# Two linear layers of a graph network: products of f32r parts become products of scaled f16 parts

## The chip, the cores and the metric

The kernel runs on 1 core of one Trainium2 chip. The metric is the device time of one launch in microseconds (us); lower is better. The engines are PE (matrix products; PEld is its loading of weights), DVE (vector), ACT (activation functions), POOL (GpSimd) and SP (issues transfers).

## What is computed

Cut to what matters from the reference (3125 nodes, 50000 edges, 256 features; N below is 3125):

```python
h = relu(layernorm(x)); x = x + relu((segment_sum(h[src], dst) + h) @ W0)
h = relu(layernorm(x)); h = (1 + eps) * h + segment_sum(h[src], dst)
h = elu(bn(h @ W1 + b1, g1, beta1))      #  256 ->  512, layer 1
h = elu(bn(h @ W2 + b2, g2, beta2))      #  512 -> 1024, layer 2
h = elu(bn(h @ W3 + b3, g3, beta3))      # 1024 ->  512, layer 3
return x + h @ W4 + b4                   #  512 ->  256, layer 4
# bn: over the N nodes, per channel, g * (h - mean) / sqrt(var + 1e-5) + beta
```

## The kernel before

The program has these stages. Up to about 300 us it builds the edge counts as a matrix `counts` in f16 and does the first graph layer. From 305 to 471 us it aggregates for the second graph layer (`aggregate1`, f16 products, L1189) and runs layer 1 (`linear1`, L1336). From 477 us on come layers 2 and 3 (`product`, L1381), and from about 752 us layer 4 (`out_chunk`, L1431).

Layers 2 and 3 keep the channels on the partitions and the nodes in the free dimension, 7 chunks of 448 nodes (`DC` = 6 full ones and a last one). A channel block of 128 is one k. Layer 2 has 4 input blocks and 8 output blocks, layer 3 has 8 and 4. Every pair of blocks takes three matmuls, high weight by high activation, high by low, and low by high, all in f32r: 96 matmuls for a chunk in either layer, 1344 in all. Layer 2 goes through a chunk in two passes of 4 output blocks (`low`, `high`), 48 matmuls each. `dense_end` goes through the last chunk output block by output block, so that each block's batch norm can start as soon as it is complete.

Around PE, for each block of a chunk: ACT computes exp and relu of the normalized value (L746, L747), DVE joins them into `t_buf` (L1055, one more than elu), subtracts 1 and rounds into `act_hi` (L1069), and writes the rest into `act_lo` (L1071). `act_hi` and `act_lo` have 4 slots in turn; a slot is free when PE has counted up `act_used`. Results leave PSUM through ACT (`z_store`, L755, with the bias), and DVE takes their statistics (`z_stats`, L1028).

The weights: SP loads W2 when 5 of the 7 chunks are aggregated (L418) and W3 after the last one (L421). POOL then splits each block of 128 rows into a rounded copy (L533) and the rest (L535); for W2 in four blocks of 1024 columns, for W3 in eight of 512. POOL works strictly in order: split of W2, batch norm constants of layer 1 (`scale_shift`, L547 to L554), split of W3, constants of layers 2 and 3. DVE in the aggregation stage does `u_half` (L917, L919; the parts of an aggregate for layer 1) and the statistics of layer 1 in one loop. In that loop PE does, for each chunk c, aggregate 0 of c+1, layer 1 of c, aggregate 1 of c+1.

Layer 4 works node tile by node tile, 128 nodes each, k outermost: for the last chunk 4 tiles (3 full and one of 53 rows of output) by 4 k. DVE adds the residual to each tile (`add_x1`, L1108), and SP stores the 3 full tiles together (L448) and the last 53 rows (L450).

Of the kernel before, what the change touches and what calls it, by code (L numbers as in the profile page):

```python
# [3 lines left out]


def gnn_two_layer_program(nc, x, src, dst, W0, eps, W1, b1, g1, be1, W2, b2, g2, be2, W3, b3, g3, be3, W4, b4, out):
# [29 lines left out]
    P = 128  # L36
# [36 lines left out]
    EXTRA = 3  # L73
    UNSPLIT = 2.0 ** -11
# [23 lines left out]
    with ctx:  # L98
# [26 lines left out]
        table = sb(ctx, "table", [P, 8], f32)  # L125
        scale = sb(ctx, "scale", [P, 2], f32)
# [61 lines left out]
        hi_w = {2: weights[:, 0:K1, 0:H2], 3: sb(dense, "w3_hi", [P, K2, H3], f32r)}  # L188
        lo_w = {2: weights[:, K1:2 * K1, 0:H2], 3: weights[:, 0:K2, H2:H2 + H3]}
        t_buf = sb(dense, "t_buf", [P, 2, DW], f32)  # L190
        dense.close()

        raw = ExitStack()
        sb(raw, "activations_in_counts_", [P, W2_ROW, AW32], f32)
        weights_raw = sb(raw, "weights_in_counts_", [P, 2 * K1, AW32], f32)
        raw_w = {2: weights_raw[:, K1:2 * K1, 0:H2], 3: weights_raw[:, 0:K2, H2:H2 + H3]}
        raw.close()
# [11 lines left out]

        base_dram = nc.dram_tensor("base_dram", (1, TILES + ET), f32, kind="Internal").ap()  # L210
# [9 lines left out]
        xs = c32[:, :, XC:XC + D]  # L220
        O = WIN
# [67 lines left out]
        x1b_done = sem("x1b_done")  # L289
        w1_in, w2_in, w3_in, w4_in = sem("w1_in"), sem("w2_in"), sem("w3_in"), sem("w4_in")  # L290
# [15 lines left out]
        x1_in = [sem("x1_in0"), sem("x1_in1")]  # L306
        o_done, o_sent = sem("o_done"), [sem("o_sent0"), sem("o_sent1")]
# [31 lines left out]
        def _(sp):  # L339
# [116 lines left out]
        def _(pool):  # L456
# [80 lines left out]
            pool.wait_ge(w2_in, 16)  # L537
# [22 lines left out]
            pool.wait_ge(w3_in, 16)  # L560
# [10 lines left out]
        def _(act):  # L571
# [177 lines left out]
            def z_store(l, c, ms, bank):  # L749
                for m in ms:  # L750
# [4 lines left out]
                    act.activation(z(m, c), two(ps[bank + m][:, 0:DW]), ACT.Identity, bias=bias[l][:, m:m + 1]).then_inc(z_out[l], 1)  # L755
# [13 lines left out]
            HALF = K2 // 2  # L769
            with act.Fori(0, DC) as c:  # L770
# [3 lines left out]
            last_store(2, 0)  # L774

# [15 lines left out]
        def _(dve):  # L791
# [248 lines left out]

            u_half(0, 0)
            u_half(1, 0)
            with dve.Fori(1, DC + 1) as c:
                u_half(0, c)
                z_stats(1, c - 1, range(K1), K1)
                u_half(1, c)
# [449 lines left out]
```

## Time and profile before

| | |
|---|---|
| median of 3 runs | 809.16 us (807.82 to 810.34) |
| profiled execution | 809.0 us |
| its span, first to last instruction | 807.2 us, mean granted clock 0.990 |
| PE busy | 752.8 us, 93% of the span |
| DVE, ACT, POOL busy | 62%, 55%, 21% |
| chain that ended last | PE 71%, DVE 10%, the rest of the engines and transfers 3% each or less, 7% "issue" |
| L1381, the products of layers 2 and 3 | 33% of the span on that chain |

How to read it: the busy share is an average over stages with different limits. "Chain" is the work that ended last, followed back from the last instruction to whatever released it. Matmuls are pipelined and their ends are modelled, so the mean ns of one matmul is longer than the distance from one start to the next; that distance, here called the pitch, is the length of a stretch without gaps divided by its matmuls. "Granted clock" is TensorE's clock as a share of 2.4 GHz.

### The profile page before, as it was taken

What the parts mean: (1) busy time and instruction counts of PE and PEld (TensorE: products, weight loads), DVE (VectorE), ACT (ScalarE), POOL (GpSimd) and SP (SyncE); (2) the same over time, 40 slices, a digit from 0 to 9 for tenths busy, and PEclk for the clock granted to TensorE, in tenths of its full rate; (3) what the DMA queues carried; (4) which work ended last, traced back from release to release, by engine and by line L of the source; (5) the groups of instructions that cost most, each with busy time, mean ns of one, the idle gap of its engine ahead of it and who ended that gap; (6) DMA issues with size and microseconds to landing.
All of it is one profiled execution on the core that took longest, in us unless ns stands there. A gap on an engine that the chain in (4) does not pass through costs nothing.

```text
span 807.2 us, 16882 instructions
## 1 busy us (share of the span) xinstructions
PE 752.8 (93%) x4834; PEld 599.5 (74%) x4834; DVE 496.9 (62%) x1306; ACT 439.9 (55%) x879; POOL 166.6 (21%) x289
## 2 busy tenths in 40 slices
PE   3977999899899998999999979999999999999797
PEld 2744877677677874666556659999999999999685
DVE  6688999899799321211122155655577777777684
ACT  3878889788688420111001145555565866665792
POOL 5500144334244221000006032500017000000400
PEclk9999999999999999999999989999999999999999
DMA  7000011111111422000020020000000100000053
GB/s 203 8 16 1 22 42 41 41 46 53 40 39 40 134 72 83 1 1 1 0 104 0 0 104 1 0 0 0 0 1 1 46 1 0 26 1 2 0 159 114
DMA packets 33109, 29.12 MB, mean 36 GB/s; under 512 B 8377, under 2 KB 31066, under 8 KB 33052
## 3 DMA queue, kind: packets, MB, share of 16 engines
q1 hardware_dynamic: 27766, 23.16, 9.3%
q10 hardware_dynamic: 5286, 5.30, 2.0%
q8 instruction: 24, 0.39, 0.2%
q14 instruction: 33, 0.27, 0.1%
HBM read 18.95 MB, written 9.49 MB: 35 GB/s over the span
## 4 chain that ended last, share of the span: by engine, by line
PE 71%; DVE 10%; issue 7%; POOL 3%; ACT 3%; DMA 2%; ACTq 1%; DVEq 1%; SPq 0%; POOLq 0%
PE ps L1381 33%; PE ps L1189 15%; PE ps L1431 5%; PE ps L1195 5%; PE ps L1336 4%; DVE oh_key L932 4%; PE ps L1162 3%; PE ps L1284 3%; DVE oh_b L926 1%; POOL ln_tmp L513 1%; DVE oh_carry L929 1%; PE ps L1218 1%; ACT counts L662 1%; DMA feat_dram<-hl 1%; DVE ln_st L898 1%
## 5 line engine op out<-in xcount | busy, mean ns | idle before, releaser
L1381 PE MATMUL ps<-act_hi,weights_in_counts 128*128 128x448 f32 x672 | 210.1, 367 | 6.0 <-issue 6.0
L662 ACT ACTIVATE counts<-ps 128x350 f32 x392 | 163.6, 492 | 26.8 <-PE ps L1287 10.2
L1195 PE MATMUL ps<-feat,counts 128*128 128x256 f16 (+1 forms) x1250 | 164.4, 273 | 1.8 <-DVE feat L848 0.9
L1381 PEld LDWEIGHTS ps<-act_hi,weights_in_counts 128*128 128x128 f32 x672 | 127.1, 189 | 16.5 <-issue 6.3
L1189 PE MATMUL ps<-counts,feat 128*128 (+1 forms) x700 | 134.8, 353 | 2.1 <-DMA feat<-feat_dram 1.1
L1195 PEld LDWEIGHTS ps<-feat,counts 128*128 (+2 forms) x1250 | 110.3, 98 | 22.1 <-issue 2.7
L1189 PEld LDWEIGHTS ps<-counts,feat 128*128 128x128 f16 x700 | 67.6, 98 | 65.3 <-issue 2.4
L746 ACT ACTIVATE e_buf<-counts,bn_shift,bn_scale 128x448 f32 (+1 forms) x112 | 84.7, 757 | 55.2 <-DVE t_buf L1055 37.3
L1284 PE MATMUL ps<-oh_key,oh_b 128*128 128x350 f16 x392 | 95.4, 314 | 16.5 <-ACT counts L662 13.4
L932 DVE TENSOR_SCALAR oh_key<-iota_key,t_key 128x350 f16<-128x350 f16 x392 | 102.7, 327 | 0.0
L738 ACT ACTIVATE counts<-ps,bias 128x448 f32 x28 | 17.7, 634 | 154.6 <-PE ps L1336 154.6
L917 DVE TENSOR_SCALAR u_hi<-ps 128x448 fp32r<-128x448 f32 x14 | 8.7, 624 | 136.5 <-PE ps L1336 83.5
L755 ACT ACTIVATE counts<-ps,bias 128x448 f32 (+1 forms) x84 | 49.9, 630 | 64.0 <-PE ps L1381 63.9
L747 ACT ACTIVATE r_buf<-counts,bn_shift,bn_scale 128x448 f32 (+1 forms) x112 | 83.8, 748 | 0.0
L1055 DVE SCALAR_TENSOR_TENSOR t_buf<-e_buf,r_buf 128x448 f32<-128x448 f32 x112 | 70.3, 627 | 19.7 <-ACT r_buf L747 19.3
L1381 PE MATMUL ps<-act_lo,weights_in_counts 128*128 128x448 f32 x224 | 82.3, 367 | 0.0
L1381 PE MATMUL ps<-act_hi,w_hi 128*128 128x448 f32 x224 | 82.0, 366 | 0.0
L1381 PE MATMUL ps<-act_lo,w_hi 128*128 128x448 f32 x224 | 81.8, 365 | 0.0
L1028 DVE BATCH_NORM_STATS2 stats<-counts x96 | 54.2, 617 | 30.5 <-ACT counts L755 30.5
L926 DVE TENSOR_TENSOR oh_b<-iota_b,t_b 128x512 f16<-128x512 f16 x98 | 67.8, 692 | 8.0 <-PE ps L1287 6.6
L1287 PE MATMUL ps<-oh_carry,oh_b 128*128 128x25 f16 x392 | 71.0, 187 | 0.9 <-issue 0.9
L1284 PEld LDWEIGHTS ps<-oh_key,oh_b 128*128 128x128 f16 x392 | 38.5, 98 | 40.7 <-ACT counts L662 14.8
(154 smaller groups left out, 933.2 us busy)
## 6 DMA issues: line engine op xcount, KB each, us to landing
weights_in_counts_<-in_L_gnn_W_dram SPq DMA_DIRECT2D x2, 2048.0 KB, 7.8
counts<-in_x_dram ACTq DMA_DIRECT2D x4, 768.0 KB, 9.1
xt<-in_x_dram SPq DMA_DIRECT2D x24, 128.0 KB
x_dram<-xt SPq DMA_DIRECT2D x24, 128.0 KB, 1.7
feat_dram<-hl SPq DMA_DIRECT2D x23, 128.0 KB, 1.9
last_rows<-x_dram SPq DMA_DIRECT2D x4, 384.0 KB, 3.4
last_rows<-x_dram SPq DMA_DIRECT2D x3, 512.0 KB, 4.6
out_dram<-last_rows SPq DMA_DIRECT2D x4, 384.0 KB
```

The lines of the kernel that those rows point to most:

```text
L662: act.activation(counts[:, :, bass.ds(first, WIN)], ps[t % BANKS][:, 0:KEYS].rearrange("p (a w) -> p a w", w=WIN), ACT.Copy).then_inc(wind ...
L746: act.activation(two(e_buf[:, k % 2, :]), z(k, c), ACT.Exp, bias=bn_shift[:, k:k + 1], scale=bn_scale[:, k:k + 1])
L747: act.activation(two(r_buf[:, k % 2, :]), z(k, c), ACT.Relu, bias=bn_shift[:, k:k + 1], scale=bn_scale[:, k:k + 1]).then_inc(er[l], 1)
L926: dve.tensor_tensor(oh_b[:, t0:t0 + 4, :], iota_b[:, :].unsqueeze(1).to_broadcast([P, 4, P]), t_b[:, bass.ds(i * RING + t0, 4)].unsqueeze( ...
L932: dve.tensor_scalar(oh_key[:, t, :], iota_key[:, :], t_key[:, bass.ds(i * RING + t, 1)], None, ALU.is_equal).then_inc(ready, 1)
L1028: dve.bn_stats(stats[:, m, bass.ds(c, 1), :], z(m, c)).then_inc(stat_done[l], 1)
L1055: dve.scalar_tensor_tensor(t_buf[:, k % 2, :], e_buf[:, k % 2, :], 1.0, r_buf[:, k % 2, :], op0=ALU.min, op1=ALU.add).then_inc(er_used[l], 1)
L1189: pe.matmul(ps[6 + f][:, 0:w], feat1[:, s, part * D + f * P:part * D + (f + 1) * P], flat_counts[:, bass.ds(s * AW + col, w)], start=(s == ...
L1195: pe.matmul(ps[6 + b][0:w, 0:D], flat_counts[:, bass.ds(s * AW + tile * P, w)], feat[:, s, part * D:(part + 1) * D], start=(s == 0 and par ...
L1284: pe.matmul(ps[t % BANKS][:, 0:KEYS], oh_b[:, slot, :], oh_key[:, slot, :], start=False, stop=True, skip_group_check=True)
L1287: ins = pe.matmul(ps[(t + 2) % BANKS][:, 0:KEYS:WIN], oh_b[:, slot, :], oh_carry[:, slot, :], start=True, stop=False, skip_group_check=True)
L1381: ins = pe.matmul(ps[bank + m][:, 0:DW], wt[l][:, k, cols], a[:, slot, :], start=(start and n == 0), stop=(stop and n == 2))
```

## The change

Layers 2 and 3 hold the parts in f16 instead of f32r. Three matmuls a pair of blocks remain. So that f16's range holds, powers of two scale the values:
- `input_scale` (DVE): from gamma and beta of the layer before, a bound on each input channel's size, and from it `in_scale` per channel; it is multiplied into the activations, and its inverse, `w_scale`, into the weights. Two times 7 small operations, right after the first `u_half`.
- `weight_top` and `spread_max`: DVE takes the largest absolute value of each row of the loaded W (4 reductions of 1024 for W2, 8 of 512 for W3) and of these over the blocks; SP writes the 128 values to DRAM, waits, and reads them back broadcast to all partitions.
- `weight_scale` (DVE): the maximum over the partitions, two factors from it by integer operations on the exponent, `out_scale`, and `w_scale` times the common factor.
- POOL multiplies each weight block by its scale in place before the two operations of the split: three passes in place of two.
- ACT's `z_store` multiplies by `out_scale`. ACT waits once for it per layer.
- The ELU step writes `t_buf` times `in_scale`, without the subtraction of 1, which adds a constant per output channel that the batch norm behind it takes out.
- DVE's two loops are written out for the iterations that hold the new steps.

Besides, `out_end` does layer 4's last chunk tile by tile (k innermost), DVE's additions wait for each tile, and SP stores 2 tiles, then 1, then the last rows.

```diff
-        weights = sb(dense, "weights_in_counts", [P, 2 * K1, AW32], f32r)
-        act_hi = sb(dense, "act_hi", [P, SLOTS + EXTRA, DW], f32r)
-        act_lo = sb(dense, "act_lo", [P, SLOTS + EXTRA, DW], f32r)
+        act_hi = sb(dense, "act_hi", [P, SLOTS + EXTRA, DW], f16)
+        act_lo = sb(dense, "act_lo", [P, SLOTS + EXTRA, DW], f16)
+        w3_hi = sb(dense, "w3_hi", [P, K2, H3], f16)
+        w3_lo = sb(dense, "w3_lo", [P, K2, H3], f16)
+        hi_w = {2: counts[:, W2_ROW:W2_ROW + K1, 0:H2], 3: w3_hi}
+        lo_w = {2: counts[:, W2_ROW:W2_ROW + K1, H2:2 * H2], 3: w3_lo}
...
+            def spread_max(l):
+                sp.wait_ge(wmax_ready[l], 1)
+                sp.dma_start(wmax_dram[l - 2, :].rearrange("(p j) -> p j", j=1), wtop[:, 0:1]).then_inc(wmax_out[l], 16)
+                sp.wait_ge(wmax_out[l], 16)
+                sp.dma_start(wmax_row[l], wmax_dram[l - 2, :].partition_broadcast(P)).then_inc(wrow_in[l], 16)
             sp.wait_ge(agg[1], 2 * W2_CHUNKS)
             sp.dma_start(raw_w[2], W2.rearrange("(k p) n -> p k n", p=P)).then_inc(w2_in, 16)
+            spread_max(2)
             sp.wait_ge(agg[1], 2 * (DC + 1))
             sp.dma_start(raw_w[3], W3.rearrange("(k p) n -> p k n", p=P)).then_inc(w3_in, 16)
+            spread_max(3)
...
             def split_weights(l, k):
+                pool.tensor_scalar(raw_w[l][:, k, :], raw_w[l][:, k, :], w_scale[l][:, k:k + 1], None, ALU.mult).then_inc(w_scaled[l], 1)
+                pool.wait_ge(w_scaled[l], k + 1)
                 pool.tensor_copy(hi_w[l][:, k, :], raw_w[l][:, k, :]).then_inc(w_hi[l], 1)
...
+            def weight_top(l, w_in):
+                K = KL[l]
+                dve.wait_ge(w_in, 16)
+                for k in range(K):
+                    mark(dve.tensor_reduce(wmax[:, k:k + 1], raw_w[l][:, k, :], AX.X, ALU.max, apply_absolute_value=True))
+                sync()
+                done(dve.tensor_tensor(wmax[:, 0:K], wmax[:, 0:K], w_scale[l][:, :], ALU.mult))
+                dve.tensor_reduce(wtop[:, 0:1], wmax[:, 0:K], AX.X, ALU.max).then_inc(wmax_ready[l], 1)
+            def weight_scale(l):
+                dve.wait_ge(wrow_in[l], 16)
+                done(dve.tensor_reduce(wtop[:, 1:2], wmax_row[l], AX.X, ALU.max))
...
+            for c in range(W2_CHUNKS, DC + 1):
+                u_half(0, c)
+                z_stats(1, c - 1, range(K1), K1)
+                if c == W2_CHUNKS:
+                    weight_top(2, w2_in)
+                    weight_scale(2)
                 u_half(1, c)
...
-                        dve.tensor_scalar(hi, t_buf[:, k % 2, :], -1.0, None, ALU.add).then_inc(hi_ready[l], 1)
+                        dve.tensor_scalar(hi, t_buf[:, k % 2, :], in_scale[l][:, k:k + 1], None, ALU.mult).then_inc(hi_ready[l], 1)
...
+            second_chunk(0)
+            weight_top(3, w3_in)
+            second_chunk(1)
+            weight_scale(3)
+            with dve.Fori(2, DC) as c:
+                second_chunk(c)
...
+            def out_end():
+                for t in range(QT):
+                    pe.wait_ge(o_done, PAIR * (DC // 2) + t + 1)
+                    p, at = TW if t == QT - 1 else P, t * P
+                    for k in range(K3):
+                        if t == 0:
+                            pe.wait_ge(act_ready[4], K3 * DC + k + 1)
+                        ins = pe.matmul(ps[4 + t][0:p, 0:D], act_in[:, k, at:at + p], w4[:, k, :], start=(k == 0), stop=(k == K3 - 1))
+                    ins.then_inc(end_done, 1)
-            out_chunk(DC // 2, 0, QT, rows=TW)
+            out_end()
```

DVE in the aggregation stage, at chunk 5. Before, this is the body of a loop (a row shows line, operation, output and input; the ISA and REGISTER_ALU rows are the loop's waits):

```order
L1028 BN_STATS stats<-counts 128x6
L916 REGISTER_ALU
L917 TENSOR_SCALAR u_hi<-ps7 128x448
L919 SCALAR_TENSOR_TENSOR u_lo<-ps7,u_hi 128x448
L1043 REGISTER_ALU
L1043 COMPARE_AND_BRANCH
```

And after, where `w0` holds the small scale tiles:

```order
L1051 BN_STATS stats<-counts 128x6 x4
L1081 TENSOR_REDUCE w0<-counts 128x1 x4
L1083 TENSOR_TENSOR w0<-w0 128x4
L1084 TENSOR_REDUCE w0<-w0 128x1
L1089 TENSOR_REDUCE w0<-w0 128x1
L1090 TENSOR_SCALAR w0<-w0 128x1
L1091 TENSOR_SCALAR w0<-w0 128x1
L1092 TENSOR_SCALAR w0<-w0 128x1
L1093 TENSOR_SCALAR w0<-w0 128x1
L1095 TENSOR_SCALAR w0<-w0 128x4
L940 TENSOR_SCALAR u_hi<-ps7 128x448
L942 SCALAR_TENSOR_TENSOR u_lo<-ps7,u_hi 128x448
```

Between the statistics and `u_half(1, 5)` stand 12 operations now, and between L1084 and L1089 the round trip through DRAM.

PE at the end of layer 4, before (ps4 to ps7 are the PSUM banks of the four tiles; the four rows come four times):

```order
L1468 COMPARE_AND_BRANCH
L1431 MATMUL ps4<-counts,last_rows 128x256
L1431 MATMUL ps5<-counts,last_rows 128x256
L1431 MATMUL ps6<-counts,last_rows 128x256
L1431 MATMUL ps7<-counts,last_rows 64x256
```

And after:

```order
L1558 COMPARE_AND_BRANCH
L1524 MATMUL ps4<-counts,last_rows 128x256 x4
L1524 MATMUL ps5<-counts,last_rows 128x256 x4
L1524 MATMUL ps6<-counts,last_rows 128x256 x4
L1524 MATMUL ps7<-counts,last_rows 64x256 x4
```

The same 16 matmuls stand there, each tile's four together.

## Rows read from the trace of the kernel before

**Rows 1.** The page, part 4: the chain by line.
```profile
PE ps L1381 33%; PE ps L1189 15%; PE ps L1431 5%; PE ps L1195 5%; PE ps L1336 4%; DVE oh_key L932 4%; PE ps L1162 3%; PE ps L1284 3%; DVE oh_b L926 1%; POOL ln_tmp L513 1%; DVE oh_carry L929 1%; PE ps L1218 1%; ACT counts L662 1%; DMA feat_
```

**Rows 2.** The chain in order of time; columns: start us, us, what.
```profile
406.11 9.47 PE ps L1189 x50
...
451.34 4.94 PE ps L1336 x24
...
477.38 269.57 PE ps L1381 x1320
```

**Rows 3.** Windows, line L1381 alone: PE busy (count), weight loads.
```profile
481.00:747.00 266.00, 266.00 (x1313) 246.19 (x1312) 1.00 0.02 6
```

**Rows 4.** Windows, all engines, the first 3 us of layer 2.
```profile
477.40:480.40 3.00, 3.00 (x8) 2.70 (x9) 1.74 (x4) 1.41 (x2) 2.63 (x7) 0.50 0.00 0
```

**Rows 5.** Groups, DVE, 640 to 735 us: busy us, mean ns, idle before.
```profile
L1055 DVE SCALAR_TENSOR_TENSOR t_buf<-e_buf,r_buf 128x448 f32<-128x448 f32 x39 | 24.1, 619 | 0.0
L1069 DVE TENSOR_SCALAR act_hi<-t_buf 128x448 fp32r<-128x448 f32 x40 | 15.7, 394 | 23.6 <-PE ps L1381 23.2
L1071 DVE SCALAR_TENSOR_TENSOR act_lo<-t_buf,act_hi 128x448 fp32r<-128x448 f32 x39 | 24.4, 626 | 1.3
L1028 DVE BATCH_NORM_STATS2 stats<-counts x20 | 11.0, 617 | 0.0
```

**Rows 6.** Groups by line, ACT, 640 to 735 us.
```profile
L746 ACT ACTIVATE e_buf<-counts,bn_shift,bn_scale 128x448 f32 x24 | 18.3, 763 | 18.7 <-DVE t_buf L1055 18.6
```

**Rows 7.** Timeline of DVE near 440 us: start us, us, what.
```profile
432.57 2.19 DVE L1028 BATCH_NORM_STATS2 stats<-counts  x4
...
441.33 0.62 DVE L917 TENSOR_SCALAR u_hi<-ps 128x448 fp32r<-128x448 f32 x1 [6.56 <-PE ps L1218]
```

**Rows 8.** DMA issues of the whole span: median us to landing.
```profile
x_dram<-xt SPq DMA_DIRECT2D x1, 64.0 KB, 2.0
...
b4row<-in_L_gnn_b_dram SPq DMA_DIRECT2D x1, 128.0 KB, 3.4
```

**Rows 9.** Waits of SP's queue.
```profile
SPq L354 <- DMA base_dram<-counts: 4.1, 1, 4.1
```

**Rows 10.** Timeline of DVE in the first 16 us.
```profile
8.60 0.68 DVE L818 TENSOR_REDUCE lohi<-counts 98x4 f32<-98x512 f32 x1
...
11.45 0.14 DVE L831 TENSOR_SCALAR range_i<-range_i 1x1 int32<-1x1 int32 x1
```

**Rows 11.** Timeline of POOL, the split of W2 and what follows it.
```profile
423.74 1.04 POOL L533 CAST weights_in_counts<-weights_in_counts_ 128x1024 fp32r<-128x1024 f32 x1 [111.95 <-DMA weights_in_counts_<-in_L_gnn_W_dram]
424.85 2.36 POOL L535 TENSOR_TENSOR weights_in_counts<-weights_in_counts_,weights_in_counts 128x1024 fp32r<-128x1024 f32 x1
...
471.63 0.24 POOL L547 TENSOR_SCALAR bn_var<-bn_mv 128x1 f32<-128x1 f32 x1 [34.13 <-DVE bn_mv L1037]
```

**Rows 12.** Groups by line, POOL, whole span.
```profile
L494 POOL TENSOR_SCALAR counts<-counts,ln_tmp 128x256 f32<-128x256 f32 x8 | 4.3, 554 | 0.3
```

**Rows 13.** Timeline of DVE in layer 2, POOL splitting W3 beside it.
```profile
507.39 2.45 DVE L1028 BATCH_NORM_STATS2 stats<-counts  x4 [5.31 <-ACT counts L755]
...
512.00 1.60 DVE L1071 SCALAR_TENSOR_TENSOR act_lo<-t_buf,act_hi 128x448 fp32r<-128x448 f32 x1
```

**Rows 14.** Timelines of ACT and DVE where layer 3 begins.
```profile
615.21 0.63 ACT L755 ACTIVATE counts<-ps,bias 128x448 f32<-128x448 f32 x1 [1.80 <-PE ps L1381]
...
627.71 0.62 DVE L1071 SCALAR_TENSOR_TENSOR act_lo<-t_buf,act_hi 128x448 fp32r<-128x448 f32 x1
```

**Rows 15.** Timeline of SP's queue at the end.
```profile
801.24 0.38 SPq L448 DMA_DIRECT2D out_dram<-last_rows  x1
801.80 0.26 SPq L450 DMA_DIRECT2D out_dram<-last_rows  x1
```

**Rows 16.** Windows after the last matmul: last two columns DMA share, GB/s.
```profile
802.00:803.00 1.00, 0.00 (x0) 0.00 (x0) 0.00 (x0) 0.00 (x0) 0.00 (x0) 1.00 0.85 289
805.00:806.00 1.00, 0.00 (x0) 0.00 (x0) 0.00 (x0) 0.00 (x0) 0.00 (x0) 0.50 0.07 25
```

More of the change, by code:

```diff
@@ L3 @@
 from contextlib import ExitStack
+import itertools
+import math
 def gnn_two_layer_program(nc, x, src, dst, W0, eps, W1, b1, g1, be1, W2, b2, g2, be2, W3, b3, g3, be3, W4, b4, out):
@@ L182, in gnn_two_layer_program @@
         sb(dense, "activations_in_counts", [P, W2_ROW, AW32], f32)
[L183 to L185 removed]
+        sb(dense, "weights_in_counts", [P, 2 * K1, AW32], f32)
+        act_hi = sb(dense, "act_hi", [P, SLOTS + EXTRA, DW], f16)
+        act_lo = sb(dense, "act_lo", [P, SLOTS + EXTRA, DW], f16)
         e_buf = sb(dense, "e_buf", [P, 2, DW], f32)
         r_buf = sb(dense, "r_buf", [P, 2, DW], f32)
[L188 to L189 removed]
         t_buf = sb(dense, "t_buf", [P, 2, DW], f32)
+        w3_hi = sb(dense, "w3_hi", [P, K2, H3], f16)
+        w3_lo = sb(dense, "w3_lo", [P, K2, H3], f16)
         dense.close()
[L193 to L197, printed above, removed]
         last = ExitStack()
@@ L208, in gnn_two_layer_program @@
         ps = [ctx.enter_context(nc.psum_tensor(f"ps{i}", [P, CW], f32)) for i in range(8)]
+        wmax_dram = nc.dram_tensor("wmax_dram", (2, P), f32, kind="Internal").ap()
         base_dram = nc.dram_tensor("base_dram", (1, TILES + ET), f32, kind="Internal").ap()
@@ L220, in gnn_two_layer_program @@
         xs = c32[:, :, XC:XC + D]
+        hi_w = {2: counts[:, W2_ROW:W2_ROW + K1, 0:H2], 3: w3_hi}
+        lo_w = {2: counts[:, W2_ROW:W2_ROW + K1, H2:2 * H2], 3: w3_lo}
+        raw_w = {2: c32[:, W2_ROW + K1:W2_ROW + 2 * K1, 0:H2], 3: c32[:, W2_ROW:W2_ROW + K2, H2:H2 + H3]}
+        small, after = w0[:, 0, :], itertools.accumulate((0, K2, K2, K2, 4, K1, K2, K1, K2, 1, 1))
+        ab_g, ab_b, wmax, wtop, in2, in3, ws2, ws3, out2, out3 = (small[:, a:b] for a, b in itertools.pairwise(after))
+        in_scale, w_scale, out_scale = {2: in2, 3: in3}, {2: ws2, 3: ws3}, {2: out2, 3: out3}
+        wmax_row = {l: w0[:, 1, (l - 2) * P:(l - 1) * P] for l in (2, 3)}
         O = WIN
@@ L289, in gnn_two_layer_program @@
         x1b_done = sem("x1b_done")
+        wmax_ready, wmax_out, wrow_in, wscale_ready, w_scaled = ({l: sem(f"{n}{l}") for l in (2, 3)} for n in ("wmax_ready", "wmax_out", "wrow_in", "wscale_ready", "w_scaled"))
         w1_in, w2_in, w3_in, w4_in = sem("w1_in"), sem("w2_in"), sem("w3_in"), sem("w4_in")
@@ L754, in z_store @@
                         wait_apart(act, prod[l], (MOUT[l] - 1) * c + m + 1)
-                    act.activation(z(m, c), two(ps[bank + m][:, 0:DW]), ACT.Identity, bias=bias[l][:, m:m + 1]).then_inc(z_out[l], 1)
+                    act.activation(z(m, c), two(ps[bank + m][:, 0:DW]), ACT.Identity, bias=bias[l][:, m:m + 1], scale=out_scale[l][:, 0:1]).then_inc(z_out[l], 1)
             def last_store(l, bank):
@@ L1041, in _ @@
             u_half(0, 0)
             u_half(1, 0)
-            with dve.Fori(1, DC + 1) as c:
+            dve.wait_ge(consts_in, 16 * 9)
+            input_scale(2)
+            input_scale(3)
+            with dve.Fori(1, W2_CHUNKS) as c:
                 u_half(0, c)
                 z_stats(1, c - 1, range(K1), K1)
+                u_half(1, c)
+            for c in range(W2_CHUNKS, DC + 1):
[4 more added lines that the diff above has]
+                    weight_scale(2)
@@ L1086, in _, with second_chunk @@
             elu(2, 0, range(K1))
-            with dve.Fori(0, DC) as c:
+            def second_chunk(c):
                 z_stats(2, c, range(HALF), 8)
@@ L1117, in _ @@
             add_x1(DC // 2 - 1, 1, QT)
-            add_x1(DC // 2, 0, QT, rows=TW)
+            dve.wait_ge(x1_in[0], 16 * (DC // 2) + 32)
+            dve.wait_ge(o_sent[0], 16 * (DC // 2) + 16)
+            for t in range(QT):
+                p = TW if t == QT - 1 else P
+                dve.wait_ge(end_done, t + 1)
+                dve.tensor_tensor(ot[0:p, 0, t, :], ps[4 + t][0:p, 0:D], x1t[0:p, 0, t, :], ALU.add).then_inc(o_done, 1)
         @block.tensor
@@ L1435, in out_chunk @@
                             ins.then_inc(prod[4], 1)
+            def out_end():
+                for t in range(QT):
+                    pe.wait_ge(o_done, PAIR * (DC // 2) + t + 1)
[5 more added lines that the diff above has]
+                    ins.then_inc(end_done, 1)
             for l in (2, 3, 4):
```

35 lines of the change are left out of this document (29 added, 6 removed).

## The prediction

> **What bounds the kernel now.** I read the chain that ended last before the busy shares. One line holds 33% of it, L1381, the products of layers 2 and 3 [rows 1]. In order of time it is a single piece without a gap, 269.57 us and 1320 matmuls [rows 2]: from the first product of layer 2 to the second output block of layer 3's last chunk, PE waits for nobody. So a change to these layers is worth what it does to the pitch of a matmul, as long as nobody else becomes late. The windows give that pitch: 266.00 us for 1313 matmuls is 202.6 ns [rows 3]. Only the first 3 us differ: there the granted clock is 0.50, the 1.2 GHz level, after PE had stood idle before layer 2, and 8 matmuls take 375 ns each [rows 4].
>
> The kernel already has f16 products of the same shape, 128x128 weights loaded for every matmul and 448 columns: the aggregation, L1189. There 50 matmuls stand on the chain with 9.47 us [rows 2]: 189.4 ns.
>
> Then the neighbours in layer 3, where a chunk takes 96 x 202.6 = 19.45 us. DVE's step for one block is 619 + 394 + 626 = 1.64 us, and 4 statistics of 617 follow: 8 x 1.64 + 2.47 = 15.6 us [rows 5]. It waits for PE before `act_hi` (23.6 us in 95) and hardly elsewhere. ACT waits for DVE's `t_buf` [rows 6], which waits for PE's slots. So PE sets the pace and DVE is next.
>
> **The pitch.** Of the 1320 matmuls, 8 lie in the half-clock window, where f16 and f32r should take the same clocks; 1312 go from 202.6 to 189.4 ns: 1312 x 13.2 = 17.3 us. The last 24 matmuls of layer 3 lie behind the piece: from there to layer 4 the chain runs through ACT, POOL and DVE, and I count them at nothing. I take the aggregation's pitch whole since operand types, shape and one weight load per matmul are the same.
>
> **DVE in layers 2 and 3.** A chunk of PE becomes 96 x 189.4 = 18.2 us against DVE's 15.6. The new `act_hi` has a per-partition scalar and f16 out; no row shows that form on f32. The bounds are 394 ns (L1069 now) and 626 (L1071, which reads two tensors) [rows 5]. At the upper one a chunk is 8 x 1.87 + 2.47 = 17.4 us, still below 18.2. I take 394, as it stays an operation with one tensor input in SBUF. The Trainium skill ("VectorE: DVE Perf Modes", What auto-detection actually checks) has the two-port mode, two results per cycle, depend on one source and SBUF on both sides, not on 16-bit types; by it too the operation stays at 394, and no run here shows the new form yet. Either way the cost on the path is nothing. ACT's `z_store` gets a scale operand in place of 1.0: nothing, ACT waits 18.7 us in 95 [rows 6].
>
> **Preparing W2.** This is the place where the change adds a wait: DVE sits in front of `u_half(1, 5)` until the maxima have been through DRAM. Its statistics end at 432.57 + 2.19 = 434.8 us [rows 7], and W2 has been there since 423.7, when POOL starts on it [rows 11]. Four reductions over 1024: a 512 one takes 0.68 [rows 10], so 0.68 to 1.36 each; I take 1.2, near the double, 4.8 us (2.7 to 5.4). Nine small operations at 0.14 [rows 10], up to twice that with their waits: 2.0 (1.3 to 2.6). Two transfers one after the other: a quiet 64 KB store lands after 2.0, a broadcast to all partitions after 3.4 [rows 8], and under load SP waited 4.1 for a tiny store [rows 9]; 5.4 (4.0 to 8.2). The sum ends at 447.0 (442.8 to 451.0). Behind it are queued the two operations of `u_half`, 0.62 each [rows 7]; PE needs them when it begins layer 1 of chunk 5 at 451.34 [rows 2], since two aggregations come first. Cover 3.1 us; at the upper bound PE waits 0.9 us.
>
> POOL then starts at 447.0 instead of 423.7, with three passes a block. Cast 1.04 and subtraction 2.36 [rows 11]; the multiplication lies between the cast's 1.04 and four times the 256-wide one, 4 x 0.554 = 2.2 [rows 12]; I take 1.6. Four blocks at 5.0 plus 0.3 for the gaps are 21 us: done at 468 (461 to 475). POOL is needed at 471.63 for the batch norm of layer 1 [rows 11], which is on the path to layer 2's first product. So it is covered by 3.6 us, and at the upper end 3 us late. Cost taken: nothing; 3 us go into the range.
>
> **Preparing W3.** DVE does 8 reductions of 512, 8 x 0.68 + 0.4 = 5.8 us, after chunk 0, where it idles 5.31 us [rows 13] (about 4.7 with faster chunks): it comes to the next statistics 1.1 us late. They start when PE begins a half chunk of 48 x 0.189 = 9.1 us, and the first product of the next chunk needs 2.2 us of statistics and one step of 1.64 by then: 5 us spare. SP's second round trip passes only the residual loads, which wait for layer 2's end. POOL's eight extra passes sit before 600 us, when nobody waits for it. They do sit beside DVE: while POOL split W3, `act_lo` took 1.60 in place of 0.63 [rows 13, 5]. The Trainium skill ("GPSIMD Engine Reference", 1. Specifications) says that POOL shares its SBUF interfaces with VectorE, in contention with two-port and two-input operations, which is the ELU step; the trace agrees, and by the rule more passes mean more slow steps. With all steps of a chunk at 2.5 times (1.60 / 0.63) the first step comes after 2.2 + 4.1 = 6.3 of 9.1 us, so this costs PE nothing either.
>
> **Where layer 3 begins** the batch norm chain races PE: block 8 is ready at 627.71 + 0.62 = 628.3; PE needs it 7 x 12 matmuls after about 615.2 [rows 14], at 632.2. With f16 these 84 matmuls are 1.1 us shorter, and so are the 84 that end layer 2, which POOL's chain need not follow: 3.9 - 2.2 = 1.7 us spare. Nothing, barely.
>
> **The end.** PE's 16 matmuls and the last addition stay where they are, and so does the last store, issued at 801.80 [rows 15]. But of the 384 KB issued at 801.24 just ahead of it, 256 KB go out when two tiles are done. At the 289 GB/s shown [rows 16] that is 0.9 us less in front of the last 53 rows, which trickle at 25 GB/s with a share of 0.07 of the engines. I take 0.9; bounds 0 (if the last store waits for nobody) and 384 / 289 = 1.3.
>
> **The sum.** 809.0 (profiled execution, 0.2 below the median, ignored) - 17.3 - 0.9 = 790.8 us.
>
> **Rivals.**
> 1. *W2 comes late.* POOL's end passes 471.6, or DVE's wait passes PE's cover. For it: both covers are 3 us, and the new operations are not in the trace. Against it: it takes the upper bounds of several terms together. At those, 0.9 + 3 = 3.9 us back: 794.7.
> 2. *Some of the pitch is not had in layer 3*: the spare 1.7 us where it begins are gone, or DVE's chunk with its waits exceeds 18.2 us. At DVE's bound a chunk stays as long as now and layer 3 keeps none of its 648 x 0.0132 = 8.6 us: 799.4.
> 3. *The change doesn't do what it says*: the pitch is set by the accumulation in PSUM or by the order of loads and stays at 202.6. Against it stands the aggregation, which also accumulates. Then only the end is gained: 808.1.
> 4. *Slower.* The ELU step in its new form costs what it cost beside POOL, all the time. It decides in layer 3, from the point where 8 steps and the statistics exceed 18.2 us, 1.97 us a step. At 2.6 a chunk is 23.3 us, and 7 of them against 19.45 lose 27 us, with layer 2's 8.7 and the end gained: 826. Against it: 1.64 today, with the same operations but for a scalar operand.
>
> **How the numbers follow.** Forecast 0.73, rival 1 0.13, rival 2 0.08, rival 3 0.03, rival 4 0.03. A measurement of this kernel tells 0.3%, 2.4 us, from no change: rival 3 is "same", 4 "slower", the rest faster: 0.94, 0.03, 0.03. The three runs spread by 1.3 us either way. The low end is the forecast with the end at its bound and that spread: 790.8 - 0.4 - 1.3 = 789.1, which I round to 789. The high end takes in rival 1 and the spread: 794.7 + 1.3 = 796. What is left out is rival 2's upper part, 3 and 4, about 0.14.
>
> **What would show it.** L1381's pitch at 189 to 190 ns in one unbroken piece of about 252 us; DVE's `act_hi` near 0.39 us and its wait for PE still there in layer 3; `u_half(1, 5)` done before layer 1 of chunk 5, and no wait of PE there; POOL through with W2 before 471 us; the time from the last matmul to the end 1 us shorter. It would be wrong if PE showed gaps in layers 2 and 3, if POOL's first batch norm operation followed a weight pass directly, or if the pitch stood above 195 ns.

## The result and the profile after

| | before | after |
|---|---|---|
| median of four runs (lowest to highest), us | 809.01 (807.82 to 810.34) | 795.36 (793.30 to 796.80) |
| ratio to before, with 95% interval | 1 | 0.9826 (0.9810 to 0.9843) |
| profiled execution; its span, us | 809.0; 807.2 | 796.4; 794.6 |

Faster by 13.7 us, 1.7%; the forecast was 790.8. The time is inside the range, but on the ground of the first rival: W2 came late. The page's chain by line first (part 4), then the chain in order of time (start us, us, what):

```profile
PE ps L1460 31%; PE ps L1268 12%; PE ps L1274 5%; PE ps L1510 4%; DVE oh_key L955 4%; PE ps L1363 4%; PE ps L1241 3%; PE ps L1415 3%; POOL counts L552 1%; DMA feat_dram<-hl 1%; DVE oh_b L949 1%; POOL counts L556 1%; POOL ln_tmp L532 1%; ACT counts L683 1%; DMA wmax_dram<-w 1%
```

```profile
305.70 8.50 PE ps L1268 x44
...
426.80 5.02 PE ps L1415 x24
...
435.24 4.51 DVE w L1081 x4
440.15 7.49 DMA wmax_dram<-w
447.66 4.39 DMA w<-wmax_dram
453.30 2.87 POOL counts L552
...
477.96 5.66 issue
483.62 247.61 PE ps L1460 x1296
...
749.10 33.60 PE ps L1510 x150
782.71 7.07 PE ps L1524 x32
```

L1460, the products of layers 2 and 3 (L1381 before), has 31% in place of 33% [rows 1]. In [rows 2] the stretch from 406 us on was PE's alone but for the batch norm. Now the chain leaves PE after 431 us, runs through DVE's maxima (L1081), two transfers and twelve passes of POOL (L552 is the multiplication, L556 the subtraction), and comes back to PE at 483.62 instead of 477.38 us. From there the products are again one piece. Windows of that line (columns: PE busy and count, granted clock, DMA share, GB/s):

```profile
487.00:731.00 244.00, 244.00 (x1288) 1.00 0.02 7
```

244.00 us for 1288 matmuls are 189.4 ns, against 202.6 in [rows 3], at the same granted clock of 1.00.

To see where the 12.6 us of span came from I cut both executions at five marks: the first aggregation, the first product of layer 2, the first matmul of layer 4, the start of its steady part, its last matmul. The chain gives four of them, PE's timeline the third (in brackets: idle before, and what ended it), here of the changed kernel and of the kernel before:

```profile
740.47 1.53 PE L1510 MATMUL ps<-counts,last_rows 128*128 128x256 f32 x6 [0.17 <-issue]
```

```profile
751.65 1.46 PE L1431 MATMUL ps<-counts,last_rows 128*128 128x256 f32 x6
```

The chain of the kernel before, its first and last mark (the second stands in [rows 2]):

```profile
305.03 8.50 PE ps L1189 x44
...
760.57 40.77 PE ps L1431 x182
```

| stretch, us | before | after | difference |
|---|---|---|---|
| start to first aggregation | 305.03 | 305.70 | +0.67 |
| to the first product of layer 2 | 172.35 | 177.92 | +5.57 |
| products of layers 2 and 3 | 274.27 | 256.85 | -17.42 |
| to the steady part of layer 4 | 8.92 | 8.63 | -0.29 |
| steady part of layer 4 | 40.77 | 40.68 | -0.09 |
| last matmul to the end | 5.86 | 4.82 | -1.04 |
| sum | 807.2 | 794.6 | -12.60 |

The pitch and the end came as forecast; the second row was not forecast. The first, 0.67, lies in code that the change does not touch: in the kernels below that mark is at 303.0 to 305.9 us.

What the 5.57 us are made of stands in the timelines. PE, at layer 1 of chunk 5, the first matmul and the ninth:

```profile
454.51 0.73 PE L1415 MATMUL ps<-u_hi,w_hi 128*128 128x448 f32 x1 [2.59 <-DVE u_lo L942]
...
457.61 0.37 PE L1415 MATMUL ps<-u_hi,w_lo 128*128 128x448 f32 x1
```

The granted clock meanwhile, in a window over all engines (third column from the end):

```profile
454.50:457.50 3.00, 2.99 (x8) 2.70 (x9) 0.00 (x0) 0.19 (x1) 2.85 (x3) 0.50 0.00 0
```

PE waits 2.59 us for `u_lo`, and then eight matmuls take 3.10 us instead of 8 x 0.206 = 1.65, at a granted clock of 0.50, the 1.2 GHz level; with the rest of the block it is 1.47 us more. DVE at the same place:

```profile
435.16 4.58 DVE L1081 TENSOR_REDUCE w<-counts 128x1 f32<-128x1024 f32 x4
...
439.97 0.16 DVE L1084 TENSOR_REDUCE w<-w 128x1 f32<-128x4 f32 x1
452.07 0.29 DVE L1089 TENSOR_REDUCE w<-w 128x1 f32<-128x128 f32 x1 [11.95 <-DMA w<-wmax_dram]
...
453.09 0.62 DVE L940 TENSOR_SCALAR u_hi<-ps 128x448 fp32r<-128x448 f32 x1
```

POOL, its first block and the first operation of the batch norm:

```profile
453.30 2.86 POOL L552 TENSOR_SCALAR counts<-counts,w 128x1024 f32<-128x1024 f32 x1 [140.38 <-DVE w L1095]
456.22 1.04 POOL L554 CAST counts<-counts 128x1024 f16<-128x1024 f32 x1
457.35 2.15 POOL L556 TENSOR_TENSOR counts<-counts 128x1024 f16<-128x1024 f32 x1
...
478.04 0.24 POOL L568 TENSOR_SCALAR bn_var<-bn_mv 128x1 f32<-128x1 f32 x1
```

DVE is through with the maxima at 440.1 and then stands for 11.95 us, with `u_half(1, 5)` (L940) queued behind. POOL starts at 453.30 and works without a gap; `bn_var` of layer 1 (L568) has no idle time in front of it, it follows the last weight pass. In [rows 11] it stood 34.13 us idle there and started at 471.63. With PE's 2.59 + 1.47 and the 0.67 from the start it would have started at 476.4; POOL is 1.7 us late on top. 4.06 + 1.7 is 5.7, of which the rest of the way (from the start of `bn_var` to the first product 5.58 us for 5.75) gives 0.2 back.

### The profile page after: what moved, and what is told of

The parts are those of the page before. It is cut to its first block, busy times and chain, and to the rows that moved or that the text cites. A ratio compares the mean times of both kernels' runs of the same rounds, so it can differ in the third digit from the quotient of the medians.

```text
span 794.6 us, 16879 instructions
## 1 busy us (share of the span) xinstructions
PE 737.8 (93%) x4834; PEld 480.7 (60%) x4834; DVE 521.4 (66%) x1348; ACT 444.3 (56%) x879; POOL 189.6 (24%) x301
## 4 chain that ended last, share of the span: by engine, by line
PE 66%; DVE 11%; issue 7%; POOL 6%; DMA 4%; ACT 3%; DVEq 1%; ACTq 1%; SPq 0%; POOLq 0%
PE ps L1460 31%; PE ps L1268 12%; PE ps L1274 5%; PE ps L1510 4%; DVE oh_key L955 4%; PE ps L1363 4%; PE ps L1241 3%; PE ps L1415 3%; POOL counts L552 1%; DMA feat_dram<-hl 1%; DVE oh_b L949 1%; POOL counts L556 1%; POOL ln_tmp L532 1%; ACT counts L683 1%; DMA wmax_dram<-w 1%
## 5 line engine op out<-in xcount | busy, mean ns | idle before, releaser
L1460 PE MATMUL ps<-act_hi,counts 128*128 128x448 f16 x448 | 123.2, 357 | 7.5 <-issue 7.5
L1363 PE MATMUL ps<-oh_key,oh_b 128*128 128x350 f16 x392 | 96.7, 317 | 15.9 <-ACT counts L683 13.3
L940 DVE TENSOR_SCALAR u_hi<-ps 128x448 fp32r<-128x448 f32 x14 | 8.7, 623 | 120.6 <-PE ps L1415 74.1
L776 ACT ACTIVATE counts<-ps,bias,w 128x448 f32 (+1 forms) x84 | 54.5, 718 | 51.0 <-PE ps L1460 51.0
L1460 PE MATMUL ps<-act_lo,counts 128*128 128x448 f16 x224 | 79.8, 356 | 0.0
L1460 PE MATMUL ps<-act_hi,w_hi 128*128 128x448 f16 x224 | 78.9, 352 | 0.0
L1460 PE MATMUL ps<-act_lo,w_hi 128*128 128x448 f16 x224 | 78.9, 352 | 0.0
L1460 PE MATMUL ps<-act_hi,w_lo 128*128 128x448 f16 x224 | 78.9, 352 | 0.0
L1460 PEld LDWEIGHTS ps<-act_hi,counts 128*128 128x128 f16 x448 | 44.2, 99 | 49.9 <-issue 9.7
L552 POOL TENSOR_SCALAR counts<-counts,w 128x512 f32<-128x512 f32 (+1 forms) x12 | 25.8, 2146 | 178.6 <-DVE w L1095 178.6
```

The lines of the kernel that those rows point to most:

```text
L1363: pe.matmul(ps[t % BANKS][:, 0:KEYS], oh_b[:, slot, :], oh_key[:, slot, :], start=False, stop=True, skip_group_check=True)
L1460: ins = pe.matmul(ps[bank + m][:, 0:DW], wt[l][:, k, cols], a[:, slot, :], start=(start and n == 0), stop=(stop and n == 2))
```

## The experiments

**The maxima of W2 one place earlier.** DVE idles between `u_half(1, 4)` and `u_half(0, 5)`, and W2 arrives there (the maxima begin at 423.98 in this kernel). Only the call moves:

```diff
+            weight_top(2, w2_in)
             for c in range(W2_CHUNKS, DC + 1):
                 u_half(0, c)
                 z_stats(1, c - 1, range(K1), K1)
                 if c == W2_CHUNKS:
-                    weight_top(2, w2_in)
                     weight_scale(2)
                 u_half(1, c)
```

> The changed kernel with one call moved: DVE takes the maxima of W2 right after u_half(1, 4), where it idles from 418.1 to 431.9 us, and still waits for the spread maximum at the old place. Theory A, W2's preparation is the whole loss: the reductions then end near 428.7, the write (7.5 us) and the broadcast (4.4 us) near 440.9, POOL's four blocks (24.7 us) run from about 442 to 467, ahead of the 471.6 us at which the batch norm of layer 1 asks for POOL; PE has no gap before layer 1 of chunk 5; the first product of layer 2 comes 5.6 us earlier than in the changed kernel, near 478.0 us, and the median falls from 795.4 to 789.8 us. Theory B, the late first product belongs to the seam between layer 1 and layer 2 itself or to something else of the change: it stays near 483, and the median above 793.

Measured 789.96 us (788.53 to 793.25, five runs), ratio 0.9766 (0.9743 to 0.9790). It went as theory A had it. The timeline of SP's queue:

```profile
428.99 0.34 SPq L428 DMA_DIRECT2D wmax_dram<-w  x1
436.45 0.33 SPq L430 DMA_DIRECT2D w<-wmax_dram  x1
```

POOL's first pass and its first operation of the batch norm:

```profile
441.73 2.86 POOL L552 TENSOR_SCALAR counts<-counts,w 128x1024 f32<-128x1024 f32 x1 [130.05 <-DVE w L1095]
...
471.87 0.24 POOL L568 TENSOR_SCALAR bn_var<-bn_mv 128x1 f32<-128x1 f32 x1 [5.51 <-DVE bn_mv L1060]
```

The chain:

```profile
477.76 248.04 PE ps L1460 x1296
```

The round trip is as long as before (7.5 us from the first issue to the second, 5.3 more to POOL's first pass), but it starts at 428.99. POOL now idles 5.51 us before the batch norm and waits for DVE's `bn_mv` there, as before the change. From the first aggregation to the first product it is 172.51 us, against 172.35 and 177.92. So W2's preparation is the whole of the second row, and the kernel is as fast as the prediction had it with all covers holding. It beats both kernels.

**DVE's wait behind `u_half(1, 5)`.** Two waits were in the way, PE's and POOL's; this kernel takes away the first alone.

```diff
                 if c == W2_CHUNKS:
                     weight_top(2, w2_in)
-                    weight_scale(2)
                 u_half(1, c)
+                if c == W2_CHUNKS:
+                    weight_scale(2)
```

> The changed kernel with DVE's wait for the spread maximum moved behind u_half(1, 5); the maxima and the transfers stay where they are. Theory A, the loss is POOL's chain (maximum, two transfers, four blocks of 6.15 us) and the stall of PE lies beside it: layer 1 of chunk 5 starts at about 451.8 with no gap, but POOL still ends at about 478.0, so the first product of layer 2 stays at about 483.6 and the median at 795.4, within 0.7 us. Theory B, the stall of PE (2.6 us and about 1.4 us of matmuls at half clock behind it) is the price and POOL only follows: the first product comes near 479.5 and the median falls to 791.4 us.

Measured 794.09 us (793.85 to 798.55, four runs), ratio 0.9826 (0.9797 to 0.9854), the ratio of the changed kernel. POOL's last pass and what follows:

```profile
474.16 2.12 POOL L556 TENSOR_TENSOR counts<-counts 128x1024 f16<-128x1024 f32 x1
476.37 0.24 POOL L568 TENSOR_SCALAR bn_var<-bn_mv 128x1 f32<-128x1 f32 x1
```

The chain, and before it PE's first matmul of layer 1 of chunk 5, now without a wait in front of it:

```profile
450.16 0.45 PE L1416 MATMUL ps<-u_hi,w_hi 128*128 128x448 f32 x1
```

```profile
481.95 247.34 PE ps L1461 x1296
```

This execution runs 1.6 us ahead of the other from the start (first aggregation at 304.11). From there to the first product it is 177.84 us, against 177.92: PE's stall is gone, and nothing is gained: theory A. The median is 1.3 us below the changed kernel's, more than the 0.7 that theory A allowed and far from theory B's 791.4; the stretch in the trace decides, not the median. The two waits lay beside each other; POOL's chain sets the time, and PE's 4.06 us were inside it.

**No maxima at all.** The maxima, their trips and `weight_scale` are left out for W2 and W3, with a constant factor in their place; SP writes three probes at the place of the first trip.

```diff
-                    weight_top(2, w2_in)
-                    weight_scale(2)
...
-            weight_top(3, w3_in)
...
-            weight_scale(3)
...
-                done(dve.tensor_scalar(w_scale[l][:, :].bitcast(i32), ab_b[:, 0:K].bitcast(i32), float(-(13 << 23)), None, ALU.add))
+                done(dve.tensor_scalar(w_scale[l][:, :].bitcast(i32), ab_b[:, 0:K].bitcast(i32), float(12 << 23), None, ALU.add))
+                dve.memset(out_scale[l][:, :], 2.0 ** -25).then_inc(wscale_ready[l], 2)
...
+                sp.dma_start(probe_dram[0, 0:P].rearrange("(p j) -> p j", j=1), wtop[:, 0:1]).then_inc(wmax_out[2], 16)
...
+                sp.dma_start(probe_dram[1, 0:P].rearrange("(p j) -> p j", p=1), w0[0:1, 1, 0:P]).then_inc(wmax_out[2], 16)
...
+                sp.dma_start(probe_dram[2, :].rearrange("(p j) -> p j", j=P), wmax_row[2]).then_inc(wmax_out[2], 16)
```

> The changed kernel without the search for the weights' maxima, for W2 and for W3: the reductions, the trips through DRAM and the small operations are left out, and the factor for the weights is a constant, 2 to the 25th; POOL's passes and the channel scales stay. In their place SP writes three probes to DRAM, one after the other, for which nobody else waits: 128 partitions of 4 bytes, one partition of 512 bytes, and 128 partitions of 512 bytes. Theory A (the loss is only W2 coming late): POOL starts when W2 is there, near 424 us, is done by 449, the first product of layer 2 comes near 478.0 and the median is 789.8 us, the same as with the maxima taken earlier, since W3's maxima are hidden. Theory B: the maxima of W3 cost something too, and the median is 1 us or more below that. Probes: if the 7.5 us of the write come from its 128 pieces of 4 bytes, the first takes 7.5 us and the other two about 2 us as the quiet 64 KB store of the kernel before; if any small write takes that long here, all three take 7 us or more.

Measured 790.55 us (788.57 to 791.62, four runs), ratio 0.9762 (0.9742 to 0.9782): the same as with the maxima taken early, so the maxima of W3, which are missing here too, cost nothing. The stretch that would show it, from the first product of layer 2 to layer 4's first matmul, is 257.22 us here and 257.27 with the maxima taken early; in both, 15 matmuls at its start ran at the lower clock. Timeline of SP's queue with the three probes, each of which waits for the one before:

```profile
421.64 0.34 SPq L429 DMA_DIRECT2D probe_dram<-w  x1
429.11 0.24 SPq L431 DMA_DIRECT2D probe_dram<-w  x1
430.19 0.35 SPq L433 DMA_DIRECT2D probe_dram<-w  x1
```

From issue to issue the write of 128 partitions of 4 bytes takes 7.47 us, the same 512 bytes from one partition 1.08. How long the third takes the trace does not tell. Where the 7.5 us go shows in the DMA view of the changed kernel, from the issue of its first such write to its landing (40 slices of 0.19 us, busy share in tenths; then KB and us to landing):

```profile
DMA  0000210000000000000000000000000000000000
...
wmax_dram<-w SPq DMA_DIRECT2D x1, 0.5 KB, 7.5
```

All packets move in the fifth and sixth slice, within 1.2 us of the issue, and none follows until the landing; in all eleven such writes of these traces the last packet ends about 1.0 us after the issue. The rest is the way from the last packet to the semaphore. Whether it is the size of the pieces or their number, the probes do not separate, since the third one's end is not in the trace. The Trainium skill ("DMA: Bandwidth & Descriptors", Anatomy of one DMA) gives a transfer a fixed cost of about 2.0 us, most of it the receipt of the write, measured for another issuing path; that completion outlasts the data agrees, the size does not: 7.5 us for the 4-byte pieces, 1.1 from issue to issue for the one row.

**The old end in the changed kernel, and the new end in the kernel before.** The first takes back `out_end`, the additions by tile and the store of two tiles; the second puts them alone into the kernel before.

```diff
-            sp.wait_ge(o_done, PAIR * (DC // 2 + 1) + 2)
-            sp.dma_start(tiled["out"][:, FULL - QT + 1:FULL - QT + 3, :], ot[:, 0, 0:2, :]).then_inc(o_sent[0], 16)
...
-            for t in range(QT):
-                p = TW if t == QT - 1 else P
-                dve.wait_ge(end_done, t + 1)
...
+            add_x1(DC // 2, 0, QT, rows=TW)
...
-            out_end()
+            out_chunk(DC // 2, 0, QT, rows=TW)
```

> The changed kernel with the end of the kernel before: the last chunk of the last layer by weight blocks over all tiles, one store for three tiles and one for the last rows. Theory A, the end gives 1.0 us: from the last matmul to the end of the span 5.9 us as in the kernel before, in place of 4.85, and the median is 796.4 us. Theory B, the 1.0 us is chance between two executions: it stays within 0.3 us of 4.85, and the median is 795.4 us.

The same lines with the signs turned, in the kernel before:

```diff
-            add_x1(DC // 2, 0, QT, rows=TW)
...
-            out_chunk(DC // 2, 0, QT, rows=TW)
+            out_end()
```

> The kernel before with the new end alone: the last chunk of the last layer tile by tile, its additions and stores. From the last matmul to the end of the span 4.85 us in place of 5.9. Theory A, from the traces so far: the order by tiles also shortens PE's layer 4 by 0.9 to 1.1 us, from 40.8 us between the steady start and the last matmul to 39.7, so the span is 2.0 us shorter and the median 807.7 against 809.7. Theory B, only the store is gained: layer 4 stays at 40.8 us and the median is 808.7.

With the old end 796.87 us (795.61 to 797.45, four runs), ratio 0.9839 (0.9822 to 0.9855). The new end alone: 807.22 us (806.54 to 808.73, five runs) against 810.16, ratio 0.9959 (0.9945 to 0.9973). Theory A held in both. The last piece of the chain, the changed kernel with the old end:

```profile
748.22 41.55 PE ps L1503 x182
```

The last pieces of the kernel before with the new end:

```profile
762.40 32.64 PE ps L1439 x150
795.05 7.07 PE ps L1453 x32
```

From the last matmul to the end of the span: 795.6 - 789.77 = 5.8 us with the old end, 806.9 - 802.12 = 4.8 with the new. The prediction had 0.9 for this. A second gain was not in it: the steady part of layer 4 takes 39.7 us with the new order at full clock, 40.8 with the old. The weight loads show where it comes from (in brackets: idle before, and what ended it; each matmul of this layer stands as two records). The kernel before:

```profile
794.47 0.19 PEld L1431 LDWEIGHTS ps<-counts,last_rows 128*64 128x64 f32 x2 [0.37 <-DVE last_rows L1108]
795.05 1.16 PEld L1431 LDWEIGHTS ps<-counts,last_rows 128*128 128x128 f32 x6 [0.39 <-issue]
...
796.54 0.19 PEld L1431 LDWEIGHTS ps<-counts,last_rows 128*64 128x64 f32 x2 [0.33 <-issue]
```

The kernel before with the new end:

```profile
794.67 5.15 PEld L1453 LDWEIGHTS ps<-counts,last_rows 128*128 128x128 f32 x24
800.16 1.49 PEld L1453 LDWEIGHTS ps<-counts,last_rows 128*64 128x64 f32 x8 [0.33 <-issue]
```

The last tile of the last chunk has 64 weight columns, the others 128. Wherever the order goes from 128 to 64 columns or back, the loads pause, and the matmuls start 0.27 to 0.32 us apart where the others of the line start 0.216 apart: 0.34 us for a visit to that tile and back. The old order visits it with each of the 4 weight blocks, the last time without a way back: 3 x 0.34 + 0.14. The new order goes there once and stays: 0.14. In the old order the first visit also waits for DVE's addition for the chunk ahead, which frees the tile's bank, but this makes the pause 0.37 in place of 0.33. Together that is 1.06 us; the lines give 40.77 - 39.72 = 1.05. In the changed kernel, at the same granted clock of 0.66 between 745 and 750 us, the old end takes 41.55 us and the new one, in the kernel with DVE's wait moved, 40.55. The medians moved by 1.5 us with the old end and by 2.9 with the new one, where both gains together are 2.0 and runs of one kernel spread by 2.

**What the 13 ns are.** The forecast took the pitch from another line, without a reason why f32r should take 13 ns more. Two kernels before the change, with less work in the second and third product: 64 of 128 output channels, or 384 of 448 columns.

```diff
-                    ins = pe.matmul(ps[bank + m][:, 0:DW], wt[l][:, k, cols], a[:, slot, :],
+                    M = P if n == 0 or (stop and n == 2) else P // 2
+                    ins = pe.matmul(ps[bank + m][0:M, 0:DW], wt[l][:, k, m * P:m * P + M], a[:, slot, :],
```

> The kernel before, with the second and third product of each block (the f32r ones with act_lo and with the low part of the weights) only for the first 64 of 128 output channels, but for the closing product of a group: these matmuls load 128x64 weights in place of 128x128, and half of the small products is left out. A weight load takes 188 ns now, and it should take about 94. Theory A, the pitch of 202.6 ns is set by the weight load, which is as long as the matmul's 448 columns: about two of three matmuls go to 189.4 ns, the mean pitch of layers 2 and 3 is about 194 ns and the time falls by about 11 us. Theory B, the load is hidden and the 13 ns belong to f32r operands as such: the pitch stays at 202 to 203 ns and the time does not change.

```diff
-                    ins = pe.matmul(ps[bank + m][:, 0:DW], wt[l][:, k, cols], a[:, slot, :],
+                    C = DW if n == 0 else DW - 64
+                    ins = pe.matmul(ps[bank + m][:, 0:C], wt[l][:, k, cols], a[:, slot, 0:C],
```

> The kernel before, with the second and third product of each block over the first 384 of 448 columns: the weight load keeps its 188 ns, the matmul has one seventh less columns, and the last 64 columns of the small products are left out. Theory A, the weight load sets the pitch: the pitch stays near 200 ns, with hardly any gain. Theory B, columns plus a fixed cost of f32r set it: these two of three matmuls fall by 64 / 448 of 187 ns, 27 ns, the mean pitch is about 185 ns, and the time falls by about 23 us.

One run each: 807.68 and 785.03 us, against 810.16. (The span of the first, 805.9 us, is 1.3 us shorter than in the profile before; 1.1 of this lies ahead of the first aggregation, in code that the edit does not touch.) Groups of weight loads between 640 and 735 us with 64 channels (busy us, mean ns, idle):

```profile
L1382 PEld LDWEIGHTS ps<-act_hi,w_hi 128*128 128x128 f32 x157 | 29.5, 188 | 9.6
L1382 PEld LDWEIGHTS ps<-act_lo,w_hi 128*64 128x64 f32 x157 | 21.1, 134 | 2.3
```

The window of its products:

```profile
481.00:747.00 266.00, 266.00 (x1317) 1.00 0.02 6
```

The window of the products with 384 columns:

```profile
481.00:715.00 234.00, 234.00 (x1268) 1.00 0.02 7
```

The loads fell from 188 to 134 ns (not to the 94 I expected), and stood idle in between; the pitch stayed: 266 / 1317 is 202.0 ns. With fewer columns it fell to 234 / 1268 = 184.5, so a matmul of 384 columns takes (3 x 184.5 - 202.6) / 2 = 175.5 ns. At the 2.4 GHz of a granted clock of 1.00, 384 columns are 160.0 ns and 448 are 186.7: an f32r matmul takes its columns plus 15.5 to 15.9 ns, an f16 one its columns plus 2.7. The weight load does not set the pitch: at 448 columns shorter loads change nothing, and 175.5 ns is less than the 188 of a load record. The gain is a fixed 13 ns for each matmul, not a share of it, as far as these two widths show. (With 384 columns the loads idle only 3.7 of 115 us, so this run alone would not exclude them.) The Trainium skill ("TensorE: Matmul & The Clock Gate", Wait — 56ns, not 53.3ns?) has start to start at columns / 2.4 GHz plus about 2.5 ns; the f16 products agree (189.4 against 189.2), the f32r ones do not.

**What the scalars per channel cost.** The kernel without maxima, with the scales of `act_hi`, `act_lo` and `z_store` as numbers in the instruction; this leaves out the channels' own scales.

```diff
-                        dve.tensor_scalar(hi, t_buf[:, k % 2, :], in_scale[l][:, k:k + 1], None, ALU.mult).then_inc(hi_ready[l], 1)
+                        dve.tensor_scalar(hi, t_buf[:, k % 2, :], 256.0, None, ALU.mult).then_inc(hi_ready[l], 1)
```

> The kernel without the search for the weights' maxima, and the scales of act_hi, act_lo (DVE) and z_store (ACT) as numbers in the instruction, 256 and 2 to the minus 25th, in place of per-channel scalars read from SBUF. In the kernels with f16 parts so far act_hi takes 453 ns, act_lo 685 and z_store 713; before it was 394, 626 and 624 to 640. Theory A, the scalar operand costs these 60 to 80 ns: 394, 626 and about 630 again. Theory B, the f16 output costs them on DVE: 453 and 685 stay, and only z_store falls. In both cases the time stays at that of the kernel it is taken from, 790.5 us, since PE waits for neither engine.

789.09 us in one run. Groups between 640 and 720 us of the changed kernel (busy us, mean ns, idle before):

```profile
L1135 DVE TENSOR_SCALAR act_hi<-t_buf,w 128x448 f16<-128x448 f32 x35 | 15.9, 453 | 9.7 <-PE ps L1460 9.0
...
L776 ACT ACTIVATE counts<-ps,bias,w 128x448 f32 x14 | 9.0, 713 | 0.0
```

The same groups of this kernel:

```profile
L1140 DVE TENSOR_SCALAR act_hi<-t_buf 128x448 f16<-128x448 f32 x36 | 14.2, 394 | 15.3 <-PE ps L1463 14.8
...
L781 ACT ACTIVATE counts<-ps,bias 128x448 f32 x12 | 6.6, 624 | 0.0
```

`act_lo` went from 685 to 626 ns likewise. A scalar read per partition costs DVE 59 ns an instruction and ACT 89; f16 output costs DVE nothing. The Trainium skill ("ScalarE: Activation LUTs", What ACT_TABLE_LOAD costs) has about 93 ns for each such operand on ACT, and the run agrees.

**The kernel with the early maxima once more.** In the traces the granted clock where layer 4 begins differs.

> The kernel with the maxima of W2 taken earlier, unchanged, in another execution. In the traces so far layer 4's steady part takes 39.7 to 42.6 us, and the granted clock at its start, after PE's three gaps, is 1.00 in two kernels and 0.66 to 0.83 in four. Theory A, this differs from execution to execution of the same kernel: the clock in the 10 us around layer 4's start differs from the 1.00 of this kernel's first profile, or another of the mixed stretches shows a lower clock. Theory B, it belongs to the kernel (its place in time): 1.00 again and 39.7 us.

789.94 us. The window of PE there in the first execution:

```profile
740.00:750.00 10.00, 7.92 (x35) 1.00 0.00 0
```

In the second:

```profile
740.00:750.00 10.00, 9.43 (x36) 0.83 0.00 0
```

1.00 and 0.83, of the same kernel: whether the clock falls after the gaps ahead of layer 4 goes with the execution. The profiled execution of the changed kernel had 0.88 in that window, and its 40.68 us for the steady part, where the new order takes 39.7 in both executions at 1.00, would fit this: about 1 us of the end's gain did not show in that profile.

## Why the prediction was right and where it failed

- *The pitch*: right. 189.4 ns in one piece, -17.4 us against -17.3; the reason under it, same operand types, held, and the two kernels with less work show that the size is a fixed cost of an f32r matmul, not the weight load. The row of 17.42 also holds the last 24 matmuls, which the prediction left out, and 12 matmuls at half clock, not 8; these took 373 ns each in f16 as in f32r, as the prediction assumed.
- *DVE in layers 2 and 3*: no cost on the path, right. But `act_hi` took 453 ns and not the 394 I chose, and `act_lo` 685 for 626, since a scalar per partition has a price of its own. The sentence on the two-port mode did not cover that: with a number in the instruction it is 394. A step is 616 + 453 + 685 = 1.75 us, a chunk 16.5 of PE's 18.2 us, and `act_hi` still waits 9.0 us for PE between 640 and 720 us. `z_store` grew by 90 ns, also beside the path. Rivals 2, 3 and 4 fell with this and the pitch.
- *Preparing W2*: the step that failed. The start (435.2) and the reductions (4.58 for 4.8) were right, the small operations shorter (1.5 for 2.0; they are eight, not nine). The two transfers took 11.9 us where I had 5.4 and at most 8.2: I priced the write of 128 times 4 bytes by a quiet 64 KB store, and it took 7.5 by itself. So the wait ended at 453.2 instead of 447.0, past the upper bound of 451.0.
- *POOL's blocks*: 6.15 us each and not 5.0. The multiplication took 2.86 us, above my upper bound of 2.2, worked out from a 256-wide one [rows 12]; 24.7 us instead of 21. The two errors, 6.3 us at DVE's end and 3.7 in POOL's work, are each larger than the cover they had, 3.1 and 3.6 us; POOL was through at 478.0, past even the 475.
- *How rival 1 was priced*: it added PE's wait and POOL's lateness, 0.9 + 3. With PE's wait alone taken away nothing was gained: what counts is the later of the two. So it is luck that the time it gave, 794.7, is near the 795.4 measured: it added two waits that lie beside each other, and had both too small (4.06 us for 0.9 and 6.4 for 3). And PE's wait had a follower I left out, eight matmuls at half clock.
- *Preparing W3, the start of layer 3*: nothing, right; the kernel without W3's maxima is no faster.
- *The end*: 1.0 us after the last matmul against 0.9; the order by tiles gives as much again inside layer 4 at full clock, which I had at nothing because the 16 matmuls stay the same: PE changes less often between 128 and 64 weight columns.
- *What is left open*: why the semaphore comes about 6 us after the last packet of the 4-byte writes, and why POOL's multiplication takes 2.86 us.

## What to carry to other kernels

Where two engines wait for one late chain, work out the later end and not the sum, and start the chain where its first engine is idle: one call moved up by 11 us gave back 5.4 of the 5.6. An operation whose form is not in the trace (many tiny pieces in a DMA, a scalar per partition on POOL) needs wider bounds than its nearest row, and a cover of 3 us is none against it. A pitch read from another line of the same types and shape carried over to 0.1 ns. Matmuls with fewer weight columns belong next to each other: in layer 4 that alone was worth 1 us.

## What the runs showed that I had not expected

A DMA of 128 pieces of 4 bytes to DRAM signals after 6.9 to 7.8 us although its data has moved within 1.2, and one row of 512 bytes within 1.1. An f32r matmul pays 16 ns beside its columns, with weight loads of 188 or 134 ns, an f16 one 2.7. In the f32 matmuls of layer 4, going to a tile of 64 weight columns and back to 128 costs 0.34 us; among the f32r ones of 448 columns, with 64 and 128 channels in turn, no such cost shows. POOL multiplies 128x1024 by a scalar per partition in 2.86 us, where its cast takes 1.04. After a stall of 2.6 us the granted clock was at the 1.2 GHz level for eight matmuls, 1.5 us more; and the same kernel showed 1.00 or 0.83 after the gaps ahead of layer 4.
